# Full-height dummy products between the score maxima of a fused attention and feed-forward kernel

**Trace summary.** How to read it: one execution, slowest core, us unless ns; L and a number is a source line. 1 busy time by engine, 2 the same in 40 slices (tenths; PEclk the granted TensorE clock), 3 DMA queues, 4 the chain that set the end, 5 groups by cost and what they waited for, 6 DMA issues and landing times. The chain is left out here.

```text
span 142.2 us, 3071 instructions; the slowest of 8 cores (134.0 to 142.2 us)
## 1 busy us (share of the span) xinstructions
PE 122.7 (86%) x1027; PEld 87.8 (62%) x1027; DVE 95.2 (67%) x272; ACT 78.3 (55%) x129; POOL 53.9 (38%) x131
## 2 busy tenths in 40 slices
PE   2999927979679999999979987999999969999950
PEld 0479714758546756776555544645676659999940
DVE  1897648392897795748997788279315455935873
ACT  3074700533341707098987799787668950675420
POOL 8465992291051223154123104014107703463370
PEclk9999995686855555589965999599599986999997
DMA  3954999841408870033400000000000000000022
GB/s 111 237 186 123 213 184 222 282 134 40 125 2 169 218 200 15 1 97 108 127 10 6 1 0 1 6 0 1 5 1 0 5 0 0 5 2 5 2 74 74
DMA packets 7420, 10.64 MB, mean 75 GB/s; under 512 B 1386, under 2 KB 4332, under 8 KB 7404
## 3 DMA queue, kind: packets, MB, share of 16 engines
q1 hardware_dynamic: 7020, 9.64, 26.0%
q0 software_dynamic: 384, 0.79, 2.5%
HBM read 4.99 MB, written 0.52 MB: 39 GB/s over the span
## 5 line engine op out<-in xcount | busy, mean ns | idle before, releaser
L1117 ACT ACTIVATE probs<-psum 128x1024 f32<-128x1024 f32 x32 | 32.2, 1024 | 15.5 <-PE psum L1337 15.4
L1316 PE MATMUL psum<-k_rows,q_rows 48*128 48x512 f32 (+1 forms) x96 | 24.1, 533 | 6.8 <-DMA q_rows<-part_q 3.2
L1337 PE MATMUL psum<-q_rows,k_rows 50*128 50x256 f32 (+3 forms) x192 | 22.2, 341 | 2.2 <-DVE row_max L960 1.8
L1337 PEld LDWEIGHTS psum<-q_rows,k_rows 50*128 50x128 f32 x192 | 18.3, 240 | 8.7 <-issue 3.4
L960 DVE CUSTOM_DVE_ANT_0 junk<-psum,mask,row_max 128x256 bf16<-128x256 f32 (+1 forms) x32 | 18.5, 615 | 7.4 <-PE psum L1316 6.2
L950 DVE TENSOR_REDUCE row_max<-psum 128x2 f32<-128x1024 f32 x16 | 19.5, 1219 | 5.1 <-PE psum L1316 5.1
L960 DVE CUSTOM_DVE_ANT_0 junk<-psum,mask 128x256 bf16<-128x256 f32 (+1 forms) x32 | 16.6, 555 | 8.4 <-PE psum L1316 6.9
L1359 PE MATMUL psum<-probs,v_all 128*32 128x256 f32 (+2 forms) x320 | 21.2, 408 | 0.0
L1316 PEld LDWEIGHTS psum<-k_rows,q_rows 48*128 48x128 f32 x96 | 11.0, 235 | 13.7 <-issue 5.5
L847 POOL CAST max_part<-row_max 128x4 fp32r<-128x4 f32 (+1 forms) x13 | 2.4, 188 | 40.9 <-DVE row_max L960 40.9
L803 POOL TENSOR_TENSOR rstd<-moments,neg_half 128x1 f32<-128x1 f32 (+1 forms) x16 | 9.5, 599 | 19.4 <-DVE moments L894 19.2
(11 more groups left out here) (140 smaller groups left out, 229.2 us busy)
## 6 DMA issues: line engine op xcount, KB each, us to landing
k_rows<-part_k SPq DMA_DIRECT2D x24, 128.0 KB, 3.1
x_in<-in_x_keys SPq DMA_DIRECT2D x4, 256.0 KB, 4.2
q_rows<-part_q POOLq DMA_DIRECT2D x12, 64.0 KB, 4.0
w_int<-in_wg SPq DMA_DIRECT2D x4, 192.0 KB, 4.1
q_rows<-part_q SPq DMA_DIRECT2D x12, 64.0 KB, 2.0
w_int<-in_wu SPq DMA_DIRECT2D x4, 192.0 KB, 3.6
w_int<-in_wd SPq DMA_DIRECT2D x4, 192.0 KB, 4.1
x<-in_x_own SPq DMA_DIRECT2D x2, 256.0 KB, 5.3
```

The lines of the kernel that those rows point to most:

```text
L1117: nc.scalar.activation(prob_pair(X, g, q, pair), psum[:, first:first + 2, 0:width], ACT.Exp, scale=HD ** -0.5)\
L1316: ins = nc.tensor.matmul(bank[odd][:, 0:n], q_stack[rows, X, pair, t * P:(t + 1) * P], k_stack[rows, half, pair, 0:n], start=True, stop=True)
L1337: ins = nc.tensor.matmul(bank[odd][:, at:at + n], k_stack[rows, j // KT, g * GP + pair, (j % KT) * P:(j % KT + 1) * P], q_stack[rows, X, g ...
```

**Old kernel.**

- time, median of 3 runs: 143.93 us (143.34 to 144.84)
- profiled execution: 143.99 us; span of its slowest core, core 3, 142.2 us
- TensorE busy, core 3: 122.7 us, 86%
- VectorE busy, core 3: 95.2 us, 67%
- ScalarE busy, core 3: 78.3 us, 55%
- max products (L1316): 96 products, 24.1 us busy
- score products (L1337): 192 products, 22.2 us busy

**Computes.**

```python
x = x + layernorm(attention(layernorm(x)))   # x: 4 x 1024 x 256, 16 heads of 16, causal
x = x + layernorm(ffn(layernorm(x)))         # hidden 768, weights int / 127

# attention
q, k, v = einsum('bsd,hde->bhse', x, W) + b  # for each of the three
scores = where(causal, einsum('bhse,bhte->bhst', q, k) / 4, -inf)
out = einsum('bhst,bhte->bshe', softmax(scores), v).reshape(...) @ W_o.T + b_o
# ffn
h = silu(x @ wg.T) * (x @ wu.T);  out = h @ wd.T
```

**Modification.**

`FILL` names how many dummy products come ahead of a task: eight ahead of the first of max0, one ahead of each other task of max0 and max1, three ahead of the second transpose of half 1's attention result (wvt) and two ahead of half 1's output product (attn). A dummy is a bf16 product of the identity, 128 rows high and 512 columns wide. It is written to the bank that the task is about to overwrite, so after that bank is free and, in a maximum task, ahead of the wait for the stacked rows. The planner counts 215 ns more for each task of the maximum passes, takes three other durations a little longer, and has new urgencies, so the order of the tasks on each engine changes as well.

```diff
+FILL = {("max0", 0, 0, 0, 0): 8, ("wvt", 1, 1): 3, ("attn", 1): 2}
+
+def fillers(task):
+    return FILL.get(task, 1 if task[0] in ("max0", "max1") else 0)
...
-                            add(("stack", *k, side, r, odd), queue, 530 if queue == "gpsimd" else 630, (name, *k, side),
+                            add(("stack", *k, side, r, odd), queue, 530 if queue == "gpsimd" else 680, (name, *k, side),
...
-        add((f"max{X}", *k), "tensor", width * 0.42 + 15, *[s for s in t if s[:4] in (("stack", half, m, 0), ("stack", X, m, 1))],
+        add((f"max{X}", *k), "tensor", width * 0.42 + 15 + 215 * 1, *[s for s in t if s[:4] in (("stack", half, m, 0), ("stack", X, m, 1))],
...
-        add(("exp", *u), "scalar", 488 if q == "B" else 860, ...
+        add(("exp", *u), "scalar", 488 if q == "B" else 915, ...
...
-LANDING = {..., "stack": 1250, ...}
+LANDING = {..., "stack": 1500, ...}
...
-HELD = {}
+HELD = {
+    ('st', 1, 3, 'C0', 0): 11, ('ln4_norm', 0, 0): 291,
+}
 URGENCY = {
...  (all entries new)
-            def keep_busy(products):
+            def keep_busy(products, bank):
                 for n in range(products):
-                    nc.tensor.matmul(psum[:, PV_BANK].rearrange("p (a n) -> p a n", n=P), ident_bf[:],
+                    nc.tensor.matmul(bank.rearrange("p (a n) -> p a n", n=P), ident_bf[:],
                                      ident_bf[:].rearrange("p (a n) -> p a n", a=1).broadcast_to([P, BANK // P, P]),
                                      start=True, stop=True)
...
                 if kind in RING:
                     bank = open_banks(task)
+                    keep_busy(fillers(task), bank[0])
```

More of the change, by code:

```diff
@@ L257, in tasks @@
             ("exp", *UNITS[n - ST_AHEAD]) if n >= ST_AHEAD else None)
-        add(("exp", *u), "scalar", 488 if q == "B" else 860, ("st", *u), ("exp", *UNITS[n - 1]) if n else None, reused and ("pv", *reused))
+        add(("exp", *u), "scalar", 488 if q == "B" else 915, ("st", *u), ("exp", *UNITS[n - 1]) if n else None, reused and ("pv", *reused))
     add(("table",), "scalar", 1350, ("exp", *UNITS[-1]))
@@ L425 @@
 HOP = {("tensor", "scalar"): 200, ("tensor", "vector"): 200, ("vector", "tensor"): 240, ("scalar", "tensor"): 220}
-LANDING = {"x_load": 1900, "wp_load": 1900, "small": 1900, "ones": 1300, "late": 1800, "w_load": 1800, "stack": 1250, "shift": 950, "store": 1350}
+LANDING = {"x_load": 1900, "wp_load": 1900, "small": 1900, "ones": 1300, "late": 1800, "w_load": 1800, "stack": 1500, "shift": 950, "store": 1350}
 EARLY = {("T_lo", "KQ"): 800, ("KQ", "KQ_p0"): (740, 0), ("w_split", "KQ"): 400, (("w_high", 1), "KQ"): 1200, (("w_split", 1), "KQ"): 1500, ("wvt_low", "attn"): 400,
@@ L432 @@
 W_BEHIND = {}
-HELD = {}
+HELD = {
+    ('st', 1, 3, 'C0', 0): 11, ('ln4_norm', 0, 0): 291,
+}
 URGENCY = {
-    ('w_split', 2): 31148, ('stack', 0, 0, 1, 0, 1): -97050, ('stack', 0, 0, 1, 2, 0): -97006, ('KQ', 0, 1): -80246, ('stack', 0, 1,
-    1, 1, 0): -42782, ('stack', 0, 1, 1, 1, 1): -103315, ('KQ', 1, 0): 38272, ('stack', 1, 0, 0, 2, 0): -22369, ('stack', 1, 0, 0,
-    2, 1): -22342, ('stack', 1, 0, 1, 0, 0): -9280, ('stack', 1, 0, 0, 1, 0): -22338, ('stack', 1, 0, 1, 2, 0): -9242, ('stack', 1,
[6 rows of a table removed]
-    ('turn_out', 0, 3): 10398, ('shift', 0, 3): -29269, ('shift', 0, 4): -64618, ('turn', 1, 2): -19523, ('turn_out', 1, 2): 2302,
[4 rows of a table removed]
[L451 to L454, removed]
+    ('w_split', 2): 27798, ('stack', 0, 0, 0, 0, 1): 31218, ('stack', 0, 0, 0, 2, 0): 255, ('stack', 0, 0, 0, 2, 1): 7432, ('stack',
+    0, 0, 1, 0, 1): 48103, ('stack', 0, 0, 1, 1, 0): 43966, ('stack', 0, 0, 1, 1, 1): 20538, ('stack', 0, 0, 0, 1, 0): 1784,
+    ('stack', 0, 0, 0, 1, 1): 7442, ('stack', 0, 0, 1, 2, 0): 49512, ('stack', 0, 0, 1, 2, 1): 88465, ('stack', 0, 1, 0, 0, 1):
+    9863, ('stack', 0, 1, 1, 1, 1): 15955, ('stack', 0, 1, 0, 1, 0): -45026, ('V', 0): 35893, ('ln1_scale', 1, 0): 15826,
+    ('ln1_scale', 1, 1): 85101, ('stack', 1, 0, 0, 0, 0): -7803, ('stack', 1, 0, 0, 0, 1): 13624, ('stack', 1, 0, 0, 2, 0): -13162,
+    ('stack', 1, 0, 0, 2, 1): 13662, ('stack', 1, 0, 0, 1, 1): -6967, ('KQ', 1, 1): -121189, ('stack', 1, 1, 0, 0, 0): -32845,
+    ('stack', 1, 1, 0, 0, 1): -32158, ('stack', 1, 1, 0, 2, 0): -39234, ('stack', 1, 1, 0, 2, 1): -37135, ('stack', 1, 1, 1, 1, 1):
[6 rows of a table added]
+    ('max1', 1, 7, 1, 1): -644, ('turn_out', 0, 0): 54607, ('turn_out', 0, 1): 61581, ('shift', 0, 4): -30540, ('turn_out', 1, 0):
[6 rows of a table added]
+    -46015, ('pv_out', 0, 3): -35117, ('norm', 0, 3): -183349, ('norm', 1, 0): -220, ('late', 2): -37953, ('w_load', 10): -4244,
+    ('w_square', 1): -50265, ('wvt', 0, 0): 31156, ('wvt_out', 0, 0): 24688, ('prod', 0, 0): 2240, ('hid_hi', 0, 1): -10109,
+    ('hid_lo', 1, 2): -54107,
 }
@@ L1267, in _ @@
             pe.wait_ge(consts_made, 1)
-            keep_busy(WARM_UP)
+            keep_busy(WARM_UP, psum[:, PV_BANK])
             pe.wait_ge(consts_made, 4)
@@ L1284, in _ @@
                 elif kind == "warm":
-                    keep_busy(WARM_BETWEEN[a[0]])
+                    keep_busy(WARM_BETWEEN[a[0]], psum[:, PV_BANK])
                 elif kind == "KQ":
```

**After the run.** Run time went up by 1.9%.

The changed kernel takes 146.55 us (median of 4 runs, 145.9 to 149.62) where the kernel before takes 143.63 us (142.05 to 144.84). The ratio is 1.0188, with a 95% interval from 1.0095 to 1.0281: slower by about 2%. The chip has a second, slower state in which the cores of a die show a lower clock; medians here are over all executions, ratios and intervals over those outside that state alone. The profiled execution took 146.25 us, and the slowest of its cores, core 0, spanned 144.4 us.

What follows compares the result with a forecast made beforehand. TensorE, often at its lower clock, was taken to bound the slowest core. From its 142.2 us span, 7.5 us (60% of some 12 net) came off and 1.8 us between span and time went on: 136.5; predicted 136 us, range 131 to 141.5.

Steps and rivals of the forecast that it cites:

- TensorE bounds the slowest core, and the clock is what sets the spans: First maximum pass to last score product: TensorE busy 5.89 to 6.00 of 6 us; spans 142.2 us at 0.813, 134.0 at 0.887.
- The clock gives back 24 us: Core 3, 18 to 108 us: about 48 us at the lower level; dense and at the upper level, TensorE needs 24 less.
- A dummy costs 0.22 us: Each 512-column dummy at full clock, pipeline taken off; 48 of them and the five late ones make 11.7 us.
- The sum: Whole kernel: 24 us gained less 11.7 us of dummies, best net some 12 us, of which about 7.5 us was counted on.
- 60% of the difference: Share of the best net counted on, about 7.5 us, since VectorE becomes the next limit and core 5 gains little.
- VectorE then becomes the next limit: VectorE, busy 5.2 to 5.5 us of 6 on the fast core, limits next; one reason for counting on only 60%.
- The route to a slower time that I named: One dummy in some 1.4 us doesn't hold the clock; dummies add 6 to 10 us, about 150 us; slower: 0.11.
- The eight ahead of the first pass are free: Their 1.8 us fall into the 3.16 us in which TensorE waits for the stacked rows, and cost nothing.
- The new order: The changed orders of tasks on the engines may take half a microsecond more.

**Why the prediction was wrong: half of the clock's loss stayed, and a dummy of another geometry costs more than its columns.**

**The main cause of the slowdown:** the dummies put more work on a TensorE that was already full than the higher clock gave back. On the slowest cores the work is worth 15.9 us at the upper clock, the clock 13.7 us. The work is that large because the 47 dummies that stand singly use the array in another geometry than the pair behind them: the maximum (and score) products use two strips of 64 rows side by side, the dummy all 128. Each adds 0.32 us. With the same dummies laid into the two strips, each 64 rows high, with the same columns and order, one adds 0.13 us (a block of dummy and pair ahead of a score product takes 0.47 and not 0.66 us), and the kernel took 135.61 us, ratio to the kernel before 0.9423 (0.9261 to 0.9585). The full-height ones made 146.55 us, ratio 1.0188.

The index used here is a core's span times its mean granted clock, roughly the span at the upper clock level.

**"TensorE bounds the slowest core, and the clock is what sets the spans": right.** The index was 115.6 to 118.9 on all eight cores before and 131.5 to 133.6 after, while the spans ran from 134.0 to 142.2 and from 135.5 to 144.4 us. On the slowest core TensorE was 86% busy before and 91% after.

**"The clock gives back 24 us": the step that failed most.** The forecast took the time at the lower level on core 3, 48 us, as all regained. As the size of the loss that was right: on the slowest core of the profile, 142.2 x (1 - 0.813) = 26.6 us went to the clock before. But 144.4 x (1 - 0.911) = 12.9 us still go to it after: a gain of 13.7 us, about half. The mean clock of the cores rose from 0.852 to 0.942 and not to 1. On core 0, the slowest, it still was 0.52 and 0.50 in the windows from 72 and from 90 us, with TensorE busy for 6.00 of 6 us, on pairs, score products, products by the values and full-height dummies themselves (2.2 and 1.8 us of the two windows' records).

**"A dummy costs 0.22 us": the other step that failed.** I halved the duration of a pair at the lower clock and took the pipeline off. That is right for dummies in a row, 0.214 us apart, but not for a single one between pairs of half height: 0.32 us to the pair's start, with the pair's weights loaded only then. The 47 of them alone make 15.0 us, where the forecast had 11.7 us for these and five others (it counted 48, but the first pass has the eight). By the index all dummies cost 15.3 us; part of that can be the clock's own rise, as the index runs from 115.6 to 118.9 within the kernel before. With two dummies instead of one, the second cost 0.20 us and the kernel took 149.59 us, so the excess is paid once ahead of a pair; with strip dummies it is gone, so it belongs to the change of geometry. The Trainium skill, page "TensorEngine Tiling (Array Packing)", section "Key Properties", says that changing the tiling mode, and not just the tile, drains the engine. The trace agrees: 0.11 us above the columns on the way from the full-height dummy to the pair, and none within the strips. The Trainium skill's page "TensorE: Matmul & The Clock Gate", section "Step-by-step: what each phase is for", says that a weight load is pulled ahead of a running product when the row groups don't conflict or when it goes to the background weight buffer. The load of the pair's weights does start with the strip dummies (72.70 for both) and only behind the full-height one (72.92 against 72.60). But dummies and pair use the same strips, so the first case isn't what allows it, and no run here shows whether the second is.

**The sum.** Gain and cost were 24 and 11.7 us in the forecast, of which 60% of the difference was to be kept. They were 13.7 and, between the two slowest cores (131.5 less 115.6), 15.9 us. That is 2.2 us the wrong way, as measured: 142.2 to 144.4 us. With the gain alone put right, the same working gives 142.8 us, already outside the range of 131 to 141.5; with the cost alone put right it gives 139.1 us, inside it. So the gain was the larger miss, and the cost turned the sign. Taking 60% was a discount on a gain; it couldn't turn the sign, and the range ended 5 us below the result.

**"VectorE then becomes the next limit": wrong for this kernel.** TensorE's waits for the row maxima shrank from 6.6 us on the slowest core before to 2.1 us after: some of the dummies ran where TensorE had waited, and TensorE stayed the limit.

**The route to a slower time that I named**, a clock that one dummy for a pair doesn't hold, came true in part. The clock did fall back in some stretches of the slowest core, but over all it rose, and the core with the clock nearly whole grew longer too: core 5 from 134.0 to 135.5 us, at 0.980.

**"The eight ahead of the first pass are free": right.** TensorE idled for another 1.39 us behind them.

**The new order** was counted as at most half a microsecond. Alone, without any dummy, it left the clock (0.851 against 0.852) and the index (117.4 against 117.3) where they were, at 143.55 us beside 143.89 us, with executions from 139.68 to 148.82. With the dummies put into the old order the index was 132.4 against 132.6, and the kernel took 145.18 us, ratio 1.011 (0.9998 to 1.0223). So the order isn't the cause of the added work. Of the 2.9 us of slowdown, though, this shows 1.3 us for the dummies alone, at the edge of what the interval resolves, and whether the other 1.4 us belong to the order stays open.

**What stays open.** The 11 us between full-height and strip dummies aren't wholly divided: 5.1 us are in the index, and the rest goes with the higher clock (0.963 against 0.942) and with cores that end closer together. Why the clock is higher without the changes of geometry wasn't tried by itself. Nor was the height's own part in the cost: with strips of 48 rows instead of 64 the clock was 0.927 and the time 139.04 us, at nearly the same work, but no run gave the full-height geometry a lower height. And no run kept the full-height dummy and only wrote the pair's second bank as well, as the strip dummies do.

**What to carry to other kernels.**

Price an inserted product by where it stands: the time from its start to the next start, between its real neighbours, and not by its columns. Compare such blocks only where the same kind of product follows. If a dummy is to keep TensorE's clock up between products that use the array in strips, lay it into the same strips. Don't count on all of the time lost to the lower clock coming back. And where an engine is full, set cost against gain on the cores that end last; span times granted clock roughly parts the work from the clock in one multiplication.

**What the runs showed of the hardware.**

- TensorE can be busy for 6.00 of 6 us and be at the lower level of its clock throughout (0.50). On core 3 of the kernel before, from 42 to 56 us, maximum and score products of 48 or 50 rows had 10.8 us of its records, products by the values and transposes, 128 rows high, 8.3 us. On core 0 of the changed kernel it happened with full-height dummies among them. The mean clock was 0.85 without dummies, 0.93 with strip dummies of 48 rows and 0.96 with 64 rows for the same columns.
- Span times mean granted clock is nearly a constant of the kernel: 117.3 us before, 132.6 after, 132.4 with the dummies in the old order, 141.9 with two dummies, 127.5 with strips of 64 rows and 126.0 with strips of 48, each within 3% between its cores.
- What a dummy adds to the pair behind it, at the upper clock level, depends on its geometry. The pair alone took 0.43 us to the next start ahead of a full-height product and 0.34 us ahead of a score product (core 5 of the kernel before, below). With a full-height dummy ahead it was 0.75 and 0.66 us, with a dummy in the two strips 0.56 and 0.47 us. So the one adds 0.32 us and the other 0.13, less than the 0.214 us of its columns. In the trace the pair's weights are loaded while the strip dummies run; that this makes the difference is argued and not shown.

```profile
60.49 0.51 PE L1316 MATMUL psum<-k_rows,q_rows 48*128 48x512 f32 x2
60.83 0.34 PE L1337 MATMUL psum<-q_rows,k_rows 50*128 50x128 f32 x4
...
74.29 0.50 PE L1316 MATMUL psum<-k_rows,q_rows 48*128 48x512 f32 x2
74.72 1.07 PE L1359 MATMUL psum<-probs,v_all 128*32 128x256 f32 x16
```
